# A mixture-of-experts stage: row gathers five tiles ahead, overlapping scatters, expert weights in six DMAs of 512 KB

### What is the reference?

```python
def _L1_ffn_ref(x, gate_weight, gate_lora_A, gate_lora_B, gate_up_proj, down_proj, ...):
    TOP_K = 2
    SCALING = 2.0
    xf = x.reshape(-1, H)                                   # 2048 tokens x 512
    gate_delta = SCALING * (gate_lora_B @ gate_lora_A)
    router_logits = xf @ gate_weight.T + xf @ gate_delta.T  # 8 experts
    probs = jax.nn.softmax(router_logits.astype(jnp.float32), axis=-1)
    routing_weights, selected = jax.lax.top_k(probs, TOP_K)
    routing_weights = routing_weights / routing_weights.sum(-1, keepdims=True)
    gup = jnp.einsum('th,eho->teo', xf, gate_up_proj)       # 512 -> 2 x 256
    gup = gup + SCALING * (LoRA term of rank 16)
    gates, h = jnp.split(gup, 2, axis=-1)
    h = jax.nn.silu(gates) * h
    out = jnp.einsum('tei,eih->teh', h, down_proj)          # 256 -> 512
    out = out + SCALING * (LoRA term of rank 16)
    out_sel = jnp.take_along_axis(out, selected[:, :, None], axis=1)
    y = jnp.einsum('tkh,tk->th', out_sel, routing_weights)
    return y.reshape(B, S, H)

x = x + jnp.tanh(g_ffn[1]) * _L1_ffn_ref(_layernorm(x), ...)
```

### What does the change do?

A load of an expert is cut into its six chunks of 512 KB, each issued when the one before it has landed; TensorE waits for all six. The buffer for gathered rows has five parts in place of three, so a gather is issued five tiles ahead. The plan gets a flag for each tile that says whether it opens an expert; a scatter waits for the scatter three tiles back, and for the two in between only if its tile opens an expert. TensorE reads the owner of a tile one tile earlier than before, ahead of the wait for its weights.

```diff
--- before.py
+++ after.py
@@ -1557,6 +1557,15 @@
 
 
 
+def load_expert(K, sp, expert_w, e):
+
+
+    for c in range(NC):
+        if e + c:
+            sp.wait_ge(K.ring_in.sem, K.ring_in.at(c - 1, e))
+        sp.dma_start(f32(K.ring[:, e % SLOTS, :, c, :]), expert_w[e, :, :, c, :]).then_inc(K.ring_in.sem, 16)
+
+
 def stage_route(K, gate_t, lora_a, lora_b_t, expert_w, tokens, out):
 
 
@@ -1609,6 +1618,7 @@
         below16, ones16 = sb("r_below16", [P, P], BF16), sb("r_ones16", [P, P], BF16)
         heads16, earlier16 = sb("r_heads16", [P, P], BF16), sb("r_earlier16", [P, P], BF16)
         number16 = sb("r_number16", [P, 2], BF16)
+        tiles = sb("r_tiles", [P, 1])
         mask4 = sb("r_mask4", [P, 4])
         upto16 = sb("r_upto16", [P, 2, E], BF16)
 
@@ -1661,19 +1671,14 @@
             sp.dma_start(b_raw[:, :], lora_b_t).then_inc(loaded.sem, 16)
             rows = tokens.rearrange("(t p) d -> p t d", p=P)
 
-            def expert(e):
-                sp.dma_start(f32(K.ring[:, e, :, :, :]).rearrange("p h c n -> p (h c n)"),
-                             expert_w[e].rearrange("p h c n -> p (h c n)")).then_inc(K.ring_in.sem, 16)
-
-            expert(0)
+            load_expert(K, sp, expert_w, 0)
             for b in range(B):
                 sp.wait_ge(normed.sem, normed.at(0, b))
                 if b:
                     sp.wait_ge(xn_stored.sem, xn_stored.at(b - 1))
                 sp.dma_start(rows[:, b * TT:(b + 1) * TT, 0:D], xn[:, b % 2, :, :]).then_inc(xn_stored.sem, 16)
                 if b in (1, 2):
-                    sp.wait_ge(K.ring_in.sem, K.ring_in.at(b - 1))
-                    expert(b)
+                    load_expert(K, sp, expert_w, b)
             sp.dma_start(out.rearrange("(t p) d -> p t d", p=P), K.x[:, :, :]).then_inc(started.sem, 16)
             sp.wait_ge(routes_made.sem, routes_made.at(B - 1))
             sp.dma_start(rows[:, :, D:ROW], route[:, :, :]).then_inc(route_stored.sem, 16)
@@ -1900,6 +1905,7 @@
                 settle(ins)
                 dve.wait_ge(firsts_made.sem, firsts_made.at(0))
                 dve.tensor_copy(K.tile_plan[0:1, NT:NT + E], p_r[0:1, 140:140 + E])
+                dve.tensor_copy(tiles[:, :], p_r[:, 134:135])
                 dve.tensor_scalar(limit[:, 0:1], p_r[:, 134:135], 4096.0, None, ALU.add)
                 dve.tensor_tensor(limit[:, 1:2], p_r[:, 134:135], not_last[:, :], ALU.add)
                 for h in range(2):
@@ -1918,6 +1924,8 @@
                 dve.tensor_scalar(picked16[:, :, :], picked[:, :, :], weight[:, 0:1], None,
                                   ALU.mult).then_inc(used_made.sem, 1)
                 dve.wait_ge(owners_made.sem, owners_made.at(0))
+                dve.scalar_tensor_tensor(K.tile_plan[0:1, NT + E:2 * NT + E], col[0:1, 0:NT], tiles[0:1, 0:1],
+                                         p_n[2][0:1, 64:64 + NT], ALU.is_ge, ALU.add)
                 dve.tensor_copy(K.ids[:, :], p_n[0][:, 0:NT])
                 dve.tensor_copy(K.owner[:, :, :].rearrange("p e j -> p (e j)"), p_n[1][:, 0:E * NT])
                 settle(dve.tensor_copy(K.tile_plan[0:1, 0:NT], p_n[2][0:1, 0:NT]))
@@ -2013,6 +2021,8 @@
                           start=True, stop=True)
                 for h in range(2):
                     pe.matmul(p_n[2][0:1, 0:NT], number16[:, h:h + 1], used16[:, h, :], start=h == 0, stop=h == 1)
+                for h in range(2):
+                    pe.matmul(p_n[2][0:1, 64:64 + NT], heads16[:, 0:1], used16[:, h, :], start=h == 0, stop=h == 1)
                 pe.wait_ge(plan_made.sem, plan_made.at(0))
                 for h in range(2):
                     ins = pe.matmul(p_n[0][:, 0:NT], table16[:, h, :], picked16[:, h, :], start=h == 0, stop=h == 1)
@@ -2046,7 +2056,8 @@
     with ExitStack() as ctx:
         sb, ps = K.scope(ctx)
         IT = I // P
-        xg = sb("e_x", [P, 3, ROW])
+        AHEAD = 5
+        xg = sb("e_x", [P, AHEAD, ROW])
         xt_hi, xt_lo = sb("e_xt_hi", [P, 2, KT, P], F32R), sb("e_xt_lo", [P, 2, KT, P], F32R)
         silu = sb("e_silu", [P, I])
         h = sb("e_h", [P, 2, I])
@@ -2059,7 +2070,7 @@
         p_ht = ps("e_ht")
         p_y = [ps(f"e_y{n}") for n in range(2)]
 
-        x_in = [Signal(K, f"e_x_in{n}", unit=16) for n in range(3)]
+        x_in = [Signal(K, f"e_x_in{n}", unit=16) for n in range(AHEAD)]
         x_turned = Signal(K, "e_x_turned")
         xt_hi_made = Signal(K, "e_xt_hi_made")
         xt_lo_made = Signal(K, "e_xt_lo_made")
@@ -2073,43 +2084,53 @@
         picked = Signal(K, "e_picked")
         weighed = Signal(K, "e_weighed")
         y_out = Signal(K, "e_y_out")
-        y_stored = Signal(K, "result_added", unit=16)
+        y_stored = [Signal(K, f"result_added{n}", unit=16) for n in range(3)]
         block = ctx.enter_context(K.nc.Block())
+
+        def landed(eng, j):
+            eng.wait_ge(y_stored[j % 3].sem, y_stored[j % 3].at(j // 3))
 
         @block.sync
         def _(sp):
             for e in range(SLOTS, E):
                 last = sp.value_load(K.tile_plan[0:1, NT + e - SLOTS:NT + e - SLOTS + 1], min_val=1, max_val=NT)
                 sp.wait_ge(y_made.sem, last)
-                sp.wait_ge(K.ring_in.sem, K.ring_in.at(e - 1))
-                sp.dma_start(f32(K.ring[:, e % SLOTS, :, :, :]).rearrange("p h c n -> p (h c n)"),
-                             expert_w[e].rearrange("p h c n -> p (h c n)")).then_inc(K.ring_in.sem, 16)
-            sp.wait_ge(y_stored.sem, y_stored.at(NT - 1))
+                load_expert(K, sp, expert_w, e)
+            for j in range(NT - 3, NT):
+                landed(sp, j)
 
         @block.gpsimd
         def _(pool):
             def gather(j):
+                if j >= AHEAD:
+                    pool.wait_ge(x_turned.sem, x_turned.at(j - AHEAD))
+                    pool.wait_ge(weighed.sem, weighed.at(j - AHEAD))
+                pool.indirect_dma_start(xg[:, j % AHEAD, :], None, tokens,
+                                        bass.IndirectOffsetOnAxis(ap=K.ids[:, j:j + 1], axis=0)
+                                        ).then_inc(x_in[j % AHEAD].sem, 16)
+
+            def scatter(j):
+                opens = pool.value_load(K.tile_plan[0:1, NT + E + j:NT + E + j + 1], min_val=0, max_val=1)
                 if j >= 3:
-                    pool.wait_ge(x_turned.sem, x_turned.at(j - 3))
-                    pool.wait_ge(weighed.sem, weighed.at(j - 3))
-                pool.indirect_dma_start(xg[:, j % 3, :], None, tokens,
-                                        bass.IndirectOffsetOnAxis(ap=K.ids[:, j:j + 1], axis=0)
-                                        ).then_inc(x_in[j % 3].sem, 16)
-
-            def scatter(j):
+                    landed(pool, j - 3)
+                for n in range(max(j - 2, 0), j):
+                    if n < 3:
+                        landed(pool, n)
+                    else:
+                        pool.wait_ge(y_stored[n % 3].sem, opens * 16 + y_stored[n % 3].at(n // 3 - 1))
+                        pool.sem_inc(K.apart, 1)
                 pool.wait_ge(y_out.sem, y_out.at(j))
-                if j:
-                    pool.wait_ge(y_stored.sem, y_stored.at(j - 1))
                 pool.indirect_dma_start(out, bass.IndirectOffsetOnAxis(ap=K.ids[:, j:j + 1], axis=0), y[:, j % 3, :],
-                                        None, compute_op=ALU.add).then_inc(y_stored.sem, 16)
-
-            for j in range(3):
+                                        None, compute_op=ALU.add).then_inc(y_stored[j % 3].sem, 16)
+
+            for j in range(AHEAD):
                 gather(j)
             for j in range(NT):
-                if j + 3 < NT:
-                    gather(j + 3)
+                if j + AHEAD < NT:
+                    gather(j + AHEAD)
                 scatter(j)
-            pool.wait_ge(y_stored.sem, y_stored.at(NT - 1))
+            for j in range(NT - 3, NT):
+                landed(pool, j)
 
         @block.scalar
         def _(act):
@@ -2137,7 +2158,7 @@
                 act.wait_ge(y_made.sem, y_made.at(j))
                 act.wait_ge(weighed.sem, weighed.at(j))
                 if j >= 3:
-                    act.wait_ge(y_stored.sem, y_stored.at(j - 3))
+                    landed(act, j - 3)
                 act.activation(y[:, j % 3, :], p_y[j % 2][:, :], ACT.Copy,
                                scale=weight[:, j % 2:j % 2 + 1]).then_inc(y_out.sem, 1)
 
@@ -2173,8 +2194,8 @@
 
             def pick(j):
 
-                dve.wait_ge(x_in[j % 3].sem, x_in[j % 3].at(j // 3))
-                dve.tensor_tensor(picks[:, j % 2, :], xg[:, j % 3, D:ROW], K.owner[:, :, j],
+                dve.wait_ge(x_in[j % AHEAD].sem, x_in[j % AHEAD].at(j // AHEAD))
+                dve.tensor_tensor(picks[:, j % 2, :], xg[:, j % AHEAD, D:ROW], K.owner[:, :, j],
                                   ALU.mult).then_inc(picked.sem, 1)
 
             def weigh(j):
@@ -2203,11 +2224,11 @@
         @block.tensor
         def _(pe):
```

(25 more changed lines are left out.)

### What did one profiled run look like?

How to read it: one execution, slowest core, us unless ns; L and a number is a source line. 1 busy time by engine, 2 the same in 40 slices (tenths; PEclk the granted TensorE clock), 3 DMA queues, 4 the chain that set the end, 5 groups by cost and what they waited for, 6 DMA issues and landing times. The chain is left out here.

```text
span 1928.1 us, 27650 instructions
## 1 busy us (share of the span) xinstructions
PE 1612.1 (84%) x8502; PEld 1336.3 (69%) x8502; DVE 1198.8 (62%) x2600; ACT 816.8 (42%) x1719; POOL 503.7 (26%) x392
## 2 busy tenths in 40 slices
PE   5577648999896999999999999999999434777785
PEld 4456536676674888888888888888888323555564
DVE  7677738665643777777777777777777655222121
ACT  3344343454442655555555555555554221222122
POOL 3667711443420200211011200121000000333232
PEclk8798878999997999999999999999999756989898
DMA  3233140455541010011001010010000441555643
GB/s 131 109 131 152 54 169 24 157 184 180 175 148 55 1 45 22 22 44 44 22 9 34 22 44 22 22 44 22 12 9 12 175 181 39 137 138 133 196 74 59
DMA packets 76304, 156.69 MB, mean 81 GB/s; under 512 B 9984, under 2 KB 26752, under 8 KB 73936
## 3 DMA queue, kind: packets, MB, share of 16 engines
q1 hardware_dynamic: 67504, 135.28, 20.4%
q0 software_dynamic: 8736, 20.61, 5.6%
HBM read 95.25 MB, written 60.62 MB: 81 GB/s over the span
## 5 line engine op out<-in xcount | busy, mean ns | idle before, releaser
L1263 POOL TENSOR_TENSOR q_rs<-q_ms,power 128x4 f32<-128x4 f32 x64 | 75.2, 1175 | 711.2 <-DVE q_ms L1380 711.2
L1329 ACT ACTIVATE prob<-p_s,a_bias,q_rs 128x512 f32<-128x512 f32 x256 | 199.3, 778 | 36.4 <-DVE a_bias L1392 36.2
L1337 ACT ACTIVATE pt_hi<-p_t 128x512 fp32r<-128x512 f32 x256 | 152.8, 597 | 66.8 <-PE p_t L1498 66.8
L1385 DVE TENSOR_REDUCE neg_max<-p_s 128x1 f32<-128x512 f32 x256 | 174.5, 682 | 1.7 <-PE p_s L99 1.7
L1406 DVE TENSOR_TENSOR pt_lo<-p_t,pt_hi 128x512 fp32r<-128x512 f32 x256 | 174.6, 682 | 0.8 <-ACT pt_hi L1337 0.8
L1498 PE MATMUL p_t<-ident,prob 128*128 128x128 f32 x1024 | 153.6, 272 | 0.5 <-DVE prob L1401 0.5
L97 PE MATMUL p_o<-pt_hi,v_in 128*128 128x256 f32 x512 | 153.8, 300 | 0.1
L1375 DVE SCALAR_TENSOR_TENSOR q_lo<-p_q,qw,q_hi 128x512 fp32r<-128x512 f32 x64 | 48.0, 751 | 167.4 <-ACT q_sq L1323 167.4
L99 PE MATMUL p_o<-pt_hi,v_in 128*128 128x256 f32 x512 | 143.0, 279 | 0.0
L98 PE MATMUL p_o<-pt_lo,v_in 128*128 128x256 f32 x512 | 142.4, 278 | 0.0
L1498 PEld LDWEIGHTS p_t<-ident,prob 128*128 128x128 f32 x1024 | 122.8, 141 | 19.3 <-DVE prob L1401 1.8
(11 more groups left out here) (329 smaller groups left out, 4388.8 us busy)
## 6 DMA issues: line engine op xcount, KB each, us to landing
e_ring<-experts_split SPq DMA_DIRECT2D x8, 3072.0 KB, 12.1
experts_split<-f_w_hi SPq DMA_DIRECT2D x48, 256.0 KB, 3.2
experts_split<-f_early SPq DMA_DIRECT2D x48, 256.0 KB, 3.3
keys_split<-k_out SPq DMA_DIRECT2D x4, 2048.0 KB, 6.4
values_split<-v_out SPq DMA_DIRECT2D x4, 2048.0 KB, 11.3
f_early<-in_L_ffn_gate_up_proj SPq DMA_DIRECT2D x32, 256.0 KB, 2.9
k_in<-keys_split SPq DMA_DIRECT2D x16, 512.0 KB, 4.9
v_in<-values_split SPq DMA_DIRECT2D x32, 256.0 KB, 2.8
```

The lines of the kernel that those rows point to most:

```text
L1329: act.activation(prob[:, u % 4, :], p_s[u % 4][:, :], ACT.Exp, bias=bias[:, u:u + 1], scale=q_rs[:, u // TT % 2, u % TT:u % TT + 1], accum ...
L1337: act.activation(pt_hi[:, u // 2 % 2, :, (u % 2) * P:(u % 2 + 1) * P], p_t[u % 2][:, :].rearrange("p (t n) -> p t n", t=TT), ACT.Copy).the ...
L1385: dve.tensor_reduce(neg_max[:, u:u + 1], p_s[u % 4][:, :], AX.X, ALU.max, negate=True).then_inc(max_made.sem, 1)
```

### How fast was the old version?

| what | value |
|---|---|
| median of 3 runs | 1936.45 us (1934.0 to 1938.38) |
| the profiled execution, own time | 1929.96 us |
| the profiled execution, span | 1928.1 us |
| routing stage, expert stage | 1507 to 1620, 1620 to 1928 us of the span |
| granted TensorE clock, 1638 to 1917 us | 0.91 |
| TensorE busy in the same stretch | 215.9 of 279 us |
| mean share of the DMA engines busy there | 0.52 |
| gather, issue to landing: least, median, most | 3.4, 4.2, 10.8 us |
| scatter, issue to landing: least, median, most | 4.3, 4.7, 12.1 us |
| load of one expert, 3 MB, issue to landing | 12.1 us |

### What was expected?

TensorE should limit the expert stage but waits for gathered rows: 80 us gained by a 5.2 us pace, less 13 given back, makes 67, rounded up to 70, so 1866 us; 1850 to 1888 in 8 of 10 cases.

### Did it help?

Run time went down by 3.1%.

The changed kernel takes 1875.96 us (median of 4 runs, 1873.47 to 1877.94) beside 1936.47 us, a ratio of 0.9689 (0.9673 to 0.9704): 60.5 us less. The forecast was 1866 us. The profiled execution took 1874.8 us, with a span of 1873.0 us.

What follows compares the result with a forecast made beforehand.

Steps and rivals of the forecast that it cites:

- the main mechanism: Expert stage: TensorE should be the limit but waits 57.1 us for gathered rows; gathers five tiles ahead save 80 us.
- the added plan steps: Routing stage: the plan steps that the change adds cost below 1 us.
- the clock: Expert stage: after a wait TensorE often runs at the lower clock, as the stage's granted clock is 0.91.
- The pace: Expert stage: most steps come near 5.12 us, taken as 5.2 us; 38 steps take 198 us in place of 278.
- The serial pieces: Expert loads: six serial pieces take up to 29 us an expert; 10 us put for TensorE's waits for weights.
- The piece itself: Expert loads: one 512 KB DMA takes 4.9 us, as in another stage.
- the first wait: Expert 5: its first product would come some 22 us after the load's request, so TensorE waits about 7 us.
- and perhaps again: Experts 6 and 7: TensorE perhaps waits for weights again, within the 10 us put for such waits.
- The overlap of scatters adds little: Expert stage: overlap adds little by itself, as a scatter lands in less than a tile without a 3 MB load before it.
- the start and cold clocks: Expert stage: 3 us put down as given back for the start and cold clocks.
- the terms: Whole forecast: 80 us gained less 13 given back (10 for waits for weights, 3 for start and cold clocks), sum 67.
- Rounding these up to 70: Whole forecast: the gain of 67 us was raised to 70, as the pieces may be quicker.

### Why was the prediction right, and which of its steps were wrong?

The forecast was 1866 us with 1850 to 1888; measured 1875.96, a gain of 60.5 us where 70 were forecast. The direction and the main mechanism hold, and the added plan steps cost next to nothing, as forecast (the first scatter comes 0.25 us later). Three steps were off, and two of them cancelled in part.

**The main cause: in the kernel before neither TensorE nor the DMA engines were the limit; rows asked for one tile ahead in effect, scatters one at a time, were.** TensorE was busy 215.9 of 279 us, the DMA engines 0.52 of the time, and a gather was issued 4.4 us before its rows were transposed (median from tile 5 on). In the changed kernel it is issued 11.7 us before, the waits for rows fell from 57.1 us to 6.6, and the time from first to last scatter from 277.8 us to 221.9. The experiments add up to the gain by their ratios. Gathers five tiles ahead alone gave 31 us (0.9838, 1900.6 us). The same with the wait for the landing put ahead of the wait for the result, and with the owner read a tile earlier, gave 23 more (0.9721, 1882.0 us). Overlapping scatters gave 27 more (0.9581, 1851.3 us), and cutting each load into six serial pieces took 21 back (0.9689, 1876.0 us). The forecast had the clock in it too, and rightly: where TensorE waits for nothing the granted clock is 1.00, with 43.60 us busy of 43.60, and it was 0.91 in the stage before.

**The pace was taken too slow.** I put 5.2 us a tile, from neighbours 5.12 us apart. The changed kernel does 4.84, which is 14 us in 38 steps, 3 of them from rounding 5.12 up. Most of the rest is the owner (the number of the expert) that TensorE reads a tile earlier. Where it is read late, the first product starts 0.61 us behind the start of the four transposes (gathers alone: 1847.23 to 1847.84), and 0.35 us where it is read early (1762.68 to 1763.03 in the changed kernel). These 0.26 us a tile are 10 us in 39 tiles if nothing hides them. The pace agrees in every kernel: between neighbours without a wait in the middle of the stage, 5.1 us a tile in the three that read late, 4.84 in the five that read early. No run had the early read alone, so its share of the time is argued from the rows, not shown by a time.

**The serial pieces were mis-sized, and this is the larger miss: 10 us forecast, 35 lost.** The piece itself was right: 4.9 us forecast, 4.7 measured. So was, nearly, the first wait: about 7 us forecast, 10.5 measured, as a load took 30.3 us and TensorE came to it 20 us after the request instead of 22. Wrong was what follows, "and perhaps again". Requests that come faster than they are served form a queue. Experts 3 and 4 have two and three tiles, so the loads of experts 5, 6 and 7 are asked for within 5 tiles and then run one behind the other: 18 pieces, 91 us. Experts 5 and 6 have four tiles each, 19.4 us of work against a load of 30, so that TensorE waits 8.3 us for expert 6 and 8.5 for expert 7. The result of tile 22 left on schedule (1745.70 us, where 22 steps of 4.84 from 1639.19 give 1745.67), that of tile 31 at 1824.75 instead of 1789.2: 35.5 us. The three waits are 27.3 of them. Behind each TensorE runs its next 12 products at the lower clock, in 5.2 us (1755.85 to 1761.07) instead of 2.9 (1763.03 to 1765.89), 2.4 us each, 7 in all. With the same six pieces issued together the kernel took 1843.1 us (0.9530 against 0.9689, or 31 us less), and with one DMA of 3 MB 1851.3. So it is the wait for each landing that costs, not the size or the number of the DMAs.

The Trainium skill, "DMA: Bandwidth & Descriptors", section "Anatomy of one DMA — SWDGE (gpsimd) path", fits a DMA of GpSimd's path as about 2.0 us plus its bytes over 436 GB/s, with the fixed part mostly the confirmation of the last byte. As an estimate from that page, six waits would be paid with 6 x 3.2 = 19 us, one with 9.2 us. These DMAs are SyncE's; they measured about 30 and 11.4 us beside running gathers and scatters, so the trace agrees in kind, and both figures are higher here.

**"The overlap of scatters adds little" came true here for a reason that the forecast did not give, and that is luck.** I wrote that a scatter lands in less than a tile. It takes 4.7 us to land, and 0.3 to 0.8 us more until the next is issued, and that sum (5.0 to 5.5 us) is above the 4.84 us that TensorE needs. So serial scatters do set a pace of their own. In the changed kernel it is hidden, since the pieces set the time: without the overlap it took 1876.8 us, 0.9 us more by the medians and 6 by the ratios (0.9721 without, 0.9689 with, in intervals that touch). With one load of 3 MB the overlap is worth 27 us (1882.0 without, 1851.3 with), since each load delays a serial scatter by 7 us that is never made good, while with overlap the next ones catch up, 3.2 us apart. Both kernels without overlap issue a scatter 0.27 us behind the landing before it; what the overlap is worth against the 0.79 us of the kernel before was not measured beside pieces.

**Small.** In the changed kernel padding tiles (35 to 38) count as tiles that open an expert, so that their scatters wait for the two before; the last four stand 5.4 to 5.5 us apart, which costs 2.5 us at the end. The balance of the forecast: 14 us too much for the pace, 25 too little for the pieces, 2.5 too little at the end, and 3 put down for the start and cold clocks, of which nothing came at the start. That is 10.5 us of error, and the traces show 11: 55.9 us less from first to last scatter, where the terms added up to 67. Rounding these up to 70 went the wrong way. That the medians are only 9.5 us from the forecast comes from the profiled execution of before, which was 6.5 us below the median.

**What the pieces buy.** With them alone on the kernel before the time fell by 6 us (1925.5, ratio 0.9969): the longest landing of a scatter fell from 12.1 to 7.5 us. Issued together they keep a part of that (9.7 us at the longest, against 13.9 with one load), which goes with the 8 us between 1843.1 and 1851.3 us (10 by the ratios). That this is the cause of them is likely from the waits for rows (1.4 against 8.8 us in the stage) but was not isolated.

### What carries over to other kernels?

Before cutting a transfer into pieces that wait for one another, multiply the landing time of one piece by their number and hold it against the shortest interval in which such transfers are asked for; when requests bunch, every load behind the first makes its user wait for what the load takes longer than the work in between. Cut a transfer, if at all, without waits between the parts: this kept a part of the gain for the others in the queue and cost nothing here. And a change of one wait can be worth next to nothing or 27 us depending on which other wait is last, so measure each part with the others in both positions.

### What did the runs show of the hardware?

- The order of two waits ahead of an indirect DMA matters. Where GpSimd waits first for the result and then for the scatter before to land, 0.79 us pass from landing to issue in the kernel before and in that with gathers alone (0.75 for the last ones, as 1885.46 to 1886.21), and 0.28 us from the result where that comes last. Where the wait for landing comes first and the result has long been there, it is 0.27 us, and 0.8 us from the result where that comes last. So in these kernels the wait that stands first is the cheap one to end last. In the changed kernel the landing waits come first too, but with the read of the flag and steps of a semaphore between the waits, and there it is 0.8 us from a landing and 0.28 from the result. This chain is of the change with scatters one at a time:

```profile
1841.95 0.27 issue
1842.22 4.77 DMA out<-e_y,e_ids
1846.99 0.27 issue
```

  The 0.52 us are 20 us in 38 steps. The two kernels with gathers five ahead, one load and serial scatters differ by 0.0117, 23 us (19 by the medians, 1900.6 and 1882.0); the earlier read of the owner differs between them as well, but every scatter of both waits for a landing, so TensorE's pace is hardly in it. The cause of the 0.52 us stays open.
- With six DMAs of 512 KB in flight beside gathers and scatters, the DMA engines reached a share of 0.99 and 292 GB/s for 35 us (1735 to 1770 us of the run with pieces issued at once), and TensorE still had 33.6 busy us of these 35.
